# Graph layers over one adjacency matrix: magnitudes at every second step, the layer steps of a chunk's end later in the queues

## The diff under test

The magnitudes of a tile's four parts are taken at steps 4 and 6 of the tile two before it and at steps 0 and 2 of the tile before it, instead of at steps 0 to 3 of the tile before it; the first two of tile 1 are taken ahead of the loop. In ScalarE's queue the scaling of a tile goes from step 6 to 7 and the diagonal from 7 to 5. The layers of a finished chunk, its scale and its head and tail stand later in the queues of ScalarE, VectorE and, for layers 2 and 3, TensorE. The held blocks are multiplied at (2, 6) and (3, 6) instead of (0, 0) and (3, 0), that of the diagonal is added in the next row, and `z_of_first` stands behind the second tail of a row instead of ahead of the first.

```diff
@@ first_sweep
-        if j == 0 and i >= 2:
+        for c in range(0, i - 1, REGIONS):
+            fills.append(("regions", t, range(c, min(c + REGIONS, i - 1))))
+        if j == 2 and i >= 2:
             fills.append(("held", i - 1, i - 2))
         if j == 3 and i >= 1:
             fills.append(("held", i - 1, i - 1))
-        for c in range(0, i - 1, REGIONS):
-            fills.append(("regions", t, range(c, min(c + REGIONS, i - 1))))
@@ scalar
             diagonal(0)
+            for h in range(PARTS // 2):
+                row_magnitudes(1, h)
             for t in range(TILES):
...
                     heads(t, q)
                     if t + 1 < TILES:
-                        if q < PARTS:
-                            row_magnitudes(t + 1, q)
-                        if q == 6:
+                        if q in (0, 2):
+                            row_magnitudes(t + 1, 2 + q // 2)
+                        if q == 5:
+                            diagonal(t + 1)
+                        if q == 7:
                             scale_part(t + 1)
-                        if q == 7:
-                            diagonal(t + 1)
-                    if i and (j, q) == (0, 4):
+                    if t + 2 < TILES and q in (4, 6):
+                        row_magnitudes(t + 2, q // 2 - 2)
+                    if i and (j, q) == (0, 6):
                         if i == 1:
                             act.wait_ge(s_w, 16 * 5)
                         layer1(i - 1)
-                    if i and (j, q) == (0, 7):
+                    if i and (j, q) == (1, 2):
                         layer2(i - 1)
-                    if i and (j, q) == (1, 3):
+                    if i and (j, q) == (2, 1):
                         layer3(i - 1)
-                    if i and (j, q) == (1, 7):
+                    if i and (j, q) == (3, 1):
                         x_head(i - 1)
-                    if (j, q) == (3, 4):
+                    if (j, q) == (3, 5):
                         act.wait_ge(s_bcast, i + 1)
@@ vector
+            def add_held(i, c):
+                n = FILLS.index(("held", i, c))
+                add_whole(n, gathered[n % 2][:, :], 1, i, c, c == 0)
+
             for t in range(TILES):
                 i, j = divmod(t, ROWS)
                 for q in range(CHUNKS):
-                    if i and (j, q) == (0, 0):
-                        z_of_first(i - 1)
...
                     tails(t, q)
+                    if (j, q) == (0, 1) and i >= 2:
+                        add_held(i - 2, i - 2)
+                    if (j, q) == (0, 1) and i:
+                        z_of_first(i - 1)
                     if q == 0:
                         scale_part(t, 2)
...
-                    if q == 1 and j == 0 and i >= 2:
-                        n = FILLS.index(("held", i - 1, i - 2))
-                        add_whole(n, gathered[n % 2][:, :], 1, i - 1, i - 2, i == 2)
-                    if q == 1 and j == 3 and i >= 1:
-                        n = FILLS.index(("held", i - 1, i - 1))
-                        add_whole(n, gathered[n % 2][:, :], 1, i - 1, i - 1, i == 1)
+                    if (j, q) == (3, 1) and i >= 2:
+                        add_held(i - 1, i - 2)
...
-                    if i and (j, q) == (1, 2):
+                    if i and (j, q) == (1, 7):
                         if i == 1:
                             dve.wait_ge(s_w, 16 * 5)
                         bias3(i - 1)
-                    if i and (j, q) == (1, 4):
+                    if i and (j, q) == (2, 3):
                         chunk_largest(i - 1)
-                    if i and (j, q) == (1, 6):
+                    if i and (j, q) == (2, 7):
                         chunk_scale(i - 1)
-                    if i and (j, q) == (2, 0):
+                    if i and (j, q) == (3, 3):
                         x_tail(i - 1)
+            add_held(CHUNKS - 2, CHUNKS - 2)
             z_of_first(CHUNKS - 1)
@@ tensor
-                    if (j, q) == (0, 0) and i >= 2:
+                    if (j, q) == (2, 6) and i >= 2:
                         held(i - 1, i - 2)
-                    if (j, q) == (3, 0) and i >= 1:
+                    if (j, q) == (3, 6) and i >= 1:
                         held(i - 1, i - 1)
...
-                    if i and (j, q) == (0, 6):
+                    if i and (j, q) == (1, 0):
                         layer2(i - 1)
-                    if i and (j, q) == (1, 1):
+                    if i and (j, q) == (1, 5):
                         layer3(i - 1)
```

## What the kernel has to compute

```python
def mlp(x, W1, b1, W2, b2, W3, b3):          # leaky ReLU with slope 0.01 after each layer
    ...

# the first of four blocks; the first of its products and its mlp are made in the first pass
u = x
for _ in range(3):
    v = mlp(adj @ u, uv_W1, uv_b1, uv_W2, uv_b2, uv_W3, uv_b3)
    u = mlp(adj @ v, vu_W1, vu_b1, vu_W2, vu_b2, vu_W3, vu_b3)
x = layernorm(x + v)
...                                           # three more blocks, with six products with adj
```

## Baseline

| | before |
|---|---|
| median of three runs | 2181.68 us (2180.76 to 2181.76) |
| the profiled execution | 2181.41 us |
| its span | 2179.6 us |
| TensorE (PE) busy | 2123.2 us, 97% |
| VectorE (DVE) busy | 1159.6 us, 53% |
| ScalarE (ACT) busy | 476.2 us, 22% |
| mean granted clock of TensorE | 0.999 |

### Profiler output for the unedited kernel

The page is one execution under the profiler, slowest core; times in us unless marked ns, Lnnn a source line. Parts: engine busy times, 40 slices in busy tenths (PEclk is TensorE's granted clock), DMA queues, the critical chain, the costliest instruction groups (busy, mean ns, idle before and its releaser), DMA issues.

```text
span 2179.6 us, 33757 instructions
## 1 busy us (share of the span) xinstructions
PE 2123.2 (97%) x13556; PEld 1189.2 (55%) x13556; DVE 1159.6 (53%) x2412; ACT 476.2 (22%) x874; POOL 47.6 (2%) x114
## 2 busy tenths in 40 slices
PE   5899999999999999999999999999999999999998
PEld 5788888865444444544444444454454444444444
DVE  7887777754434333433653674474353353344356
ACT  7877776622001101200210110010000000000000
POOL 0000000000000000000000000000000000000000
PEclk9999999999999999999999999999999999999999
DMA  9999998793662564576256456547626635746693
GB/s 339 364 335 306 295 289 281 249 329 131 252 251 104 207 236 177 194 258 257 86 207 249 150 218 248 197 171 269 262 110 233 265 158 213 262 181 232 251 368 133
DMA packets 114169, 507.58 MB, mean 233 GB/s; under 512 B 12768, under 2 KB 18272, under 8 KB 70112
## 3 DMA queue, kind: packets, MB, share of 16 engines
q1 hardware_dynamic: 112096, 499.14, 63.4%
q0 software_dynamic: 1920, 6.29, 0.9%
HBM read 434.08 MB, written 71.30 MB: 232 GB/s over the span
## 4 chain that ended last, share of the span: by engine, by line
PE 88%; DVE 7%; ACT 3%; issue 2%; ACTq 0%; POOL 0%; DVEq 0%; POOLq 0%
PE bank L1008 26%; PE bank L1010 26%; PE bank L1009 26%; PE bank L1019 3%; ACT ysum L563 2%; DVE blocks L729 2%; PE bank L1104 2%; PE bank L1089 2%; PE bank L1082 2%; DVE blocks L735 2%; ACT blocks L595 1%; PE bank L1137 1%; DVE y_part L769 0%; PE bank L1135 0%; PE bank L1133 0%
## 5 line engine op out<-in xcount | busy, mean ns | idle before, releaser
L1008 PE MATMUL bank<-blocks,x_parts 128*128 128x512 f16 (+1 forms) x3836 | 1181.5, 323 | 29.6 <-DVE blocks L735 29.5
L1009 PE MATMUL bank<-blocks,x_parts 128*128 128x512 f16 (+1 forms) x3836 | 1180.8, 323 | 0.0
L1010 PE MATMUL bank<-blocks,x_parts 128*128 128x512 f16 (+1 forms) x3836 | 1180.1, 323 | 0.0
L769 DVE SCALAR_TENSOR_TENSOR y_part<-bank,x_undo,y_part 128x512 f32<-128x512 f32 x545 | 408.5, 749 | 721.0 <-PE bank L1010 721.0
L1008 PEld LDWEIGHTS bank<-blocks,x_parts 128*128 128x128 f16 x3836 | 375.8, 98 | 335.3 <-DVE blocks L735 35.9
L1009 PEld LDWEIGHTS bank<-blocks,x_parts 128*128 128x128 f16 x3836 | 375.9, 98 | 297.6 <-issue 21.9
L1010 PEld LDWEIGHTS bank<-blocks,x_parts 128*128 128x128 f16 x3836 | 375.9, 98 | 292.2
L649 ACT ACTIVATE x_parts<-x_f,x_scale 128x512 f16<-128x512 f32 x80 | 57.7, 722 | 670.3 <-DVE x_scale L712 670.3
L735 DVE TENSOR_TENSOR blocks<-bank,blocks 128x512 f16<-128x512 f32 x256 | 170.5, 684 | 45.0 <-ACT blocks L595 44.6
L1019 PE MATMUL bank<-ident,blocks 128*128 128x128 f32 x1024 | 158.8, 279 | 18.1 <-DVE blocks L729 17.9
L595 ACT ACTIVATE blocks<-bank 128x512 f16<-128x512 f32 x256 | 149.4, 600 | 35.8 <-PE bank L1019 35.1
(11 more groups left out here) (86 smaller groups left out, 780.4 us busy)
## 6 DMA issues: line engine op xcount, KB each, us to landing
blocks<-adjT SPq DMA_DIRECT2D x343, 1024.0 KB, 4.8
blocks<-adj SPq DMA_DIRECT2D x128, 512.0 KB, 5.8
adjT<-blocks SPq DMA_DIRECT2D x256, 256.0 KB, 5.2
x_f<-x POOLq DMA_DIRECT2D x16, 256.0 KB, 5.1
x<-x_f POOLq DMA_DIRECT2D x8, 256.0 KB, 3.7
result<-x_f SPq DMA_DIRECT2D x8, 256.0 KB, 4.5
mat<-mats SPq DMA_DIRECT2D x1, 704.0 KB, 12.5
vec<-rowvecs SPq DMA_DIRECT2D x1, 256.0 KB, 5.4
```

The lines of the kernel that those rows point to most:

```text
L769: nc.vector.scalar_tensor_tensor(y_part[:, i, :], src, x_undo[:, s % 2, c:c + 1], y_part[:, i, :], ALU.mult, ALU.add).then_inc(s_evict, 1)
L1008: nc.tensor.matmul(to, x_parts[:, s % 2, k, 0, :], head, start=start, stop=False)
L1009: nc.tensor.matmul(to, x_parts[:, s % 2, k, 0, :], tail, start=False, stop=False)
L1010: return nc.tensor.matmul(to, x_parts[:, s % 2, k, 1, :], head, start=False, stop=stop)
```

## Timing with the edit

The edit saved 1.4% of the run time.

The changed kernel takes 2150.9 us (median of four runs, 2150.47 to 2153.11) against 2181.7 us: a ratio of 0.9862, 95% interval 0.9848 to 0.9876, or 30.8 us less. The forecast was 2167 us with 2158 to 2179 us as the range, so the kernel gained twice what was forecast.

The account below looks back on a forecast made before the run. The prediction took TensorE's 24.8 us of lost time in the first pass as the bound. Winning back 13 us of it plus 2 us at the start made 15 us, for 2167 us, range 2158 to 2179 us.

Parts of the forecast that it names:

- TensorE loses 24.8 us in the first pass, and only that can be won: First pass, 40 to 465 us: TensorE loses 21.5 us before multiplications and 3.3 us before transposes; later sweeps offer nothing.
- 13 of these 24.8 us come back: First pass: the change wins back 13 us of TensorE's 24.8 us of lost time.
- Rows 0 and 1 win little, as ScalarE is nearly full there: First two rows of the first pass: ScalarE is itself nearly full, so little is won; no size given.
- Two magnitudes in ScalarE's idle time at the start are worth 2 us: Before the loop: two magnitudes of 1064 ns move into ScalarE's idle time, worth up to 2.1 us, counted as 2 us.
- VectorE stands behind ScalarE, and the layer steps free most of ScalarE's 53 us of waiting: First pass: ScalarE waits 30.7 us for layer 1's product and 22.6 us for the scale; later layer steps free most.
- The feared cost: Each row's first multiplication: later z adds 4.1 us on VectorE; 2.5 us showing in seven rows costs 17.5 us, giving 2184 us.

## Looking back

### Why the prediction was wrong: the stops sized by the wrong row, and VectorE's own waits left out

The main cause of the 30.8 us: in the first pass the small steps at the end of a row chunk (its three layers, its scale, the head and tail of its new x) stood in the engines' queues mostly one step behind what they depend on. ScalarE and VectorE waited at them, the tails behind them came late, and TensorE stopped. With these steps alone put back to their old places the changed kernel took 2176.8 us, so they bring 25.9 us. How much of this goes through ScalarE's waits and how much through VectorE's is not separated; ScalarE's step of layer 1, put back alone, costs 7.0 us. With the spread magnitudes alone put back it took 2154.0 us (3.1 us), with the step that unscales a finished row chunk (z) alone put back ahead of the tails 2156.4 us (5.5 us).

This is how a stop of ScalarE looks in the kernel before (start us, us, what, idle before), and the same step in the changed kernel:

```profile
250.76 0.40 ACT L580 ACTIVATE diag<-ident,row_undo 128x128 bf16<-128x128 f32 x1
254.70 0.72 ACT L649 ACTIVATE x_parts<-x_f,x_scale 128x512 f16<-128x512 f32 x1 [3.53 <-DVE x_scale L712]
255.33 0.58 ACT L595 ACTIVATE blocks<-bank 128x512 f16<-128x512 f32 x1
```

```profile
246.69 0.73 ACT L649 ACTIVATE x_parts<-x_f,x_scale 128x512 f16<-128x512 f32 x1
```

Before, ScalarE waits 3.53 us for the scale that VectorE makes only behind its own tails and scalings, and the next head (L595) stands behind it. After, this step stands two steps behind the scale on VectorE, (2, 7) to (3, 1), instead of one, (1, 6) to (1, 7), and it does not wait. The Trainium skill, "TensorE: Matmul & The Clock Gate", section "Architectural detail: the array is 16× 32×32, not 1× 128×128", calls ScalarE's and VectorE's queues strictly first in, first out; the trace agrees, as the head at 255.33 us did not pass the waiting step, though TensorE had transposed its block by 250.92 us.

TensorE's longest stop in this stretch, 1.81 us up to 252.48 us, does not come from that wait, which lasts until 254.70 us. VectorE's timeline before it shows where it comes from:

```profile
246.44 0.69 DVE L812 TENSOR_TENSOR y<-bank,vec 128x512 f32<-128x512 f32 x1 [1.30 <-PE bank L1104]
...
248.92 1.27 DVE L729 TENSOR_SCALAR_CACHE_REDUCE blocks<-blocks,row_scale 128x1024 f32<-128x1024 f32 x1
...
251.15 0.68 DVE L884 TENSOR_REDUCE part_max<-x_f 128x1 f32<-128x512 f32 x1
251.75 1.28 DVE L735 TENSOR_TENSOR blocks<-bank,blocks 128x512 f16<-128x512 f32 x2
```

VectorE waits 1.30 us for layer 3's product, then works without a break on other tails, a scaling, additions and the largest magnitude of the new x, and comes to the two tails at 251.75 us, whose heads ScalarE had finished by 249.25 us. For the first of these tails TensorE had stopped. Behind ScalarE's wait of 3.53 us, the tail of the late head waits only 0.55 us (255.94 us), and TensorE's weight loads 0.19 us for that tail.

Point by point (row 0 is what comes before layer 1 of the first row chunk, row 1 what lies between that and layer 1 of the second):

- *TensorE loses 24.8 us in the first pass, and only that can be won.* This step failed, and its size is the term that was wrong. It was read from the waits of the matmul rows (21.5 and 3.3 us). The weight loads of the same matmuls waited 41.7 us, and that was the true size: 31.6 us of it went, for 30.8 us of time. In this pass the matmuls have 128 columns and follow each other 0.055 us apart, while a record lasts 0.22 us, so a stop is counted short (1.57 us for one that the weight load puts at 1.81 us) and 25 of 66 stops at the multiplications did not appear at all. Of the stops hidden in this way 11.5 us left (31.6 less the 20.1 us of the matmul rows). PE's busy time fell by 8.2 us with the same 13556 matmuls; the remaining 3.3 us aren't accounted for. The Trainium skill, "Perfetto Trace Analysis", section "Identifying the Most-Contended Engine", advises to judge how near TensorE is to its roofline by the share of its peak FLOPs and the busy share of its weight loads, and not by the busy share of its matmuls, since pipelined matmuls make the latter a bad measure. For the first pass this trace agrees: from the first layer 1 to the second the matmuls' share rises from 91% to 97%, that of the weight loads from 77% to 86%. For the later sweeps it does not bear out the share of the weight loads: from 700 to 1200 us of the kernel before most of the 2314 matmuls have 512 columns, and they come every 0.216 us, about four times the 0.055 us of 128 columns, so TensorE is full; the weight loads are busy for 237.6 us there.
- *13 of these 24.8 us come back.* This share was too small, too. Of the matmul rows' waits 20.1 us went (81%), of the weight loads' 31.6 of 41.7 us (76%), not 52%.
- *Rows 0 and 1 win little, as ScalarE is nearly full there.* Half wrong. From the first layer 1 to the second (row 1) 6.8 us went, the most of any row. ScalarE had 41.4 us of work in 51.7 us there, 80%; its share in a fixed slice, 35.6 of 40 us, had hidden 10 us of waiting in one row. Row 0 won nothing.
- *Two magnitudes in ScalarE's idle time at the start are worth 2 us.* Not in the sum: layer 1 of the first chunk came at 74.45 us against 73.55 us. With the magnitudes alone changed it came at 72.18 us, and with z alone put back ahead of the tails at 72.30 us, so the magnitudes do bring some 1.3 us at the start and the later z takes more than that: at the end of row 0 TensorE stopped for 2.60 us at z.
- *VectorE stands behind ScalarE, and the layer steps free most of ScalarE's 53 us of waiting.* The second half is right: 30.7 us at layer 1 became 1.8 us in the pass, and 22.6 us at the scale went. But the length of these waits is no price. With layer 1's step on ScalarE alone early again, ScalarE waited 21.5 us more in the pass and the kernel lost 7.0 us; with the other layer steps early again, ScalarE waited 29.4 us more (at layer 2, at layer 3 and at the scale) and the kernel lost 23.1 us. The first half is not the whole path: VectorE waited for ScalarE's heads for 44.7 us in the one and for 44.6 us in the other. What differs is VectorE's own wait for layer 3's product, which the prediction left out: 0.7 us in the one and 12.2 us in the other, 7.6 us in the kernel before and 0.7 us in the changed one. When each stop of the weight loads is followed back through VectorE's timeline to its last gap, this wait is behind about 16 of the 34.8 us with the other layer steps early, and behind none with layer 1 alone early; but no run moved it alone. Nor is it shown that TensorE pays only for what is left of a wait when the blocks transposed and copied ahead are used up: no run counted them.
- *The feared cost: z behind two tails, a scaling and an addition holds TensorE in every row.* It showed in one row: 2.60 us, once, in row 0, where that addition isn't made yet. In the later rows no matmul waits for z. With z ahead of the tails VectorE stood 27.4 us at z instead of 4.7 us, and the kernel lost 5.5 us on the whole, though its first 74 us were 2.1 us shorter.

The weight loads' waits on VectorE (from 40 us to the end of the first pass, all such lines summed) follow the time through all eight kernels that ran (each wait is from one trace):

| kernel | weight loads wait, us | time, us |
|---|---|---|
| before | 41.7 | 2181.7 |
| all layer steps back | 36.8 | 2176.8 |
| magnitudes alone changed | 35.3 | 2174.1 |
| all layer steps but layer 1 on ScalarE back | 34.8 | 2174.0 |
| layer 1 on ScalarE alone back | 17.5 | 2158.0 |
| z back ahead of the tails | 16.0 | 2156.4 |
| magnitudes back | 12.2 | 2154.0 |
| changed kernel | 10.1 | 2150.9 |

What stays open: the held blocks were not moved alone, so that their share, if any, isn't known, and the layer steps were not moved on one engine at a time. The magnitudes are worth 6.8 us alone and 3.1 us on top of the rest, and with magnitudes, held blocks and z moved but the layer steps at their old places the kernel was at 2176.8 us, 2.7 us slower than with the magnitudes alone (2174.1 us): the parts don't simply add up.

### What to carry to other kernels

Where small matmuls follow each other closely, size TensorE's stops by the waits of its weight loads and not by the matmul rows: here 41.7 us against 24.8 us, and 31.6 us of the former were won. This does not carry over to long matmuls, where the weight loads stand still without a stop (in the later sweeps they are busy for 237.6 of 500 us). A step that depends on another engine belongs so far behind its input's maker that it finds the input ready, as everything behind it waits too; distances of mostly one step in the queue cost 25.9 us here in all, and with two or more the waits all but went (ScalarE still waited 9.3 us at layer 2). Don't price such a wait by its length, and don't take the longest one for the one that matters: start at a stop of TensorE, go to the engine that released it, and follow that engine's timeline back to its last gap.

### What the runs showed of the hardware that was not expected

After TensorE's stop of 2.60 us at z, ahead of layer 1 of the first row chunk, the granted clock of the changed kernel fell. Busy time by engine (PE, PEld, DVE, ACT, POOL), granted clock, DMA share and GB/s, of three stretches of 2 us:

```profile
66.00:68.00 2.00, 0.21 (x2) 0.00 (x0) 2.00 (x5) 2.00 (x5) 0.00 (x0) 1.00 1.03 410
68.00:70.00 2.00, 1.19 (x17) 1.15 (x18) 1.97 (x6) 1.02 (x3) 0.00 (x0) 0.96 1.04 412
70.00:72.00 2.00, 2.00 (x17) 2.00 (x16) 1.56 (x5) 1.63 (x3) 0.00 (x0) 0.50 1.07 387
```

TensorE did next to nothing from 66 to 68 us and was at 0.50 of its clock, its 1.2 GHz level, from 70 to 72 us; 17 matmuls were in that stretch, their starts 0.107 us apart instead of 0.055 us. In the kernel before the granted clock stayed at 1.00 from 60 to 74 us. The stop alone does not bring the fall about: with layer 1's step on ScalarE alone put back, TensorE had the same stop of 2.60 us at z, and its clock stayed at 1.00. From 60 to 74 us, the changed kernel and then that one:

```profile
60.00:74.00 14.00, 11.40 (x135) 10.54 (x134) 12.26 (x23) 11.56 (x25) 0.00 (x0) 0.88 1.04 400
60.00:74.00 14.00, 11.40 (x159) 10.62 (x158) 12.77 (x27) 11.75 (x24) 0.00 (x0) 1.00 1.05 399
```

Both were busy for 11.40 us, the one with 135 matmuls and the other with 159. A stop can thus cost more than its own length, which no row of waits shows; when it does stays open here.
